# xDeepFM tower: rows transposed into PSUM as well, products with one factor in PSUM, triples over three banks

**Trace summary.** How to read it: one execution, slowest core, us unless ns; L and a number is a source line. 1 busy time by engine, 2 the same in 40 slices (tenths; PEclk the granted TensorE clock), 3 DMA queues, 4 the chain that set the end, 5 groups by cost and what they waited for, 6 DMA issues and landing times.

```text
span 188.6 us, 3486 instructions
## 1 busy us (share of the span) xinstructions
PE 155.3 (82%) x1274; PEld 149.7 (79%) x1274; DVE 106.7 (57%) x357; ACT 96.7 (51%) x218; POOL 118.4 (63%) x111
## 2 busy tenths in 40 slices
PE   6699995439999993259999961999999529999995
PEld 6599983349999993159999960999999419999983
DVE  1782899599980595588009928940396479200010
ACT  2189989916979011117992111379901206995011
POOL 5877778887887788777777877777788710000000
PEclk9999998556999999958999999589999997999999
DMA  6950000000000000110010001010000000000000
GB/s 144 388 181 16 14 14 7 14 7 16 7 10 14 16 10 10 12 16 12 12 17 14 7 10 16 12 12 14 14 7 8 12 7 0 0 0 2 0 3 0
DMA packets 5342, 5.08 MB, mean 27 GB/s; under 512 B 2353, under 2 KB 4529, under 8 KB 5330
## 3 DMA queue, kind: packets, MB, share of 16 engines
q0 software_dynamic: 3360, 1.72, 6.1%
q1 hardware_dynamic: 1906, 3.15, 4.8%
q10 hardware_dynamic: 64, 0.07, 0.1%
HBM read 4.93 MB, written 0.00 MB: 26 GB/s over the span
## 4 chain that ended last, share of the span: by engine, by line
POOL 61%; issue 17%; PE 16%; DMA 3%; POOLq 1%; DVE 1%; ACT 1%; DVEq 0%
POOL emb L277 61%; PE tri_ps L606 7%; PE z_ps L618 5%; DMA emb<-in_tbl,idx 1%; DMA idx<-in_ids 1%; PE h_ps L648 1%; PE tri_ps L648 1%; POOLq L107 1%; PE h_ps L666 1%; PE tri_ps L666 0%; PE h_ps L628 0%; DVE diag L239 0%; PE y_ps L676 0%; PE h_ps L623 0%; ACT h_sb L793 0%
## 5 line engine op out<-in xcount | busy, mean ns | idle before, releaser
L277 POOL DMA_INDIRECT emb<-in_tbl,idx x104 | 117.0, 1125 | 32.3 <-issue 31.4
L606 PE MATMUL tri_ps<-diag,pairs 128*112 128x108 f32 (+1 forms) x512 | 57.8, 282 | 11.8 <-DVE diag L239 11.8
L606 PEld LDWEIGHTS tri_ps<-diag,pairs 128*112 128x112 f32 (+1 forms) x512 | 57.3, 197 | 12.6 <-issue 12.6
L756 ACT COPY triples<-tri_ps 112x352 f32<-112x352 f32 (+1 forms) x64 | 49.7, 849 | 23.2 <-PE tri_ps L606 23.0
L338 DVE TENSOR_TENSOR pairs<-emb_t 128x384 f32<-128x384 f32 (+13 forms) x108 | 49.6, 615 | 0.1
L618 PE MATMUL z_ps<-triples,fold 106*128 106x128 f32 (+1 forms) x352 | 40.0, 275 | 0.0
L618 PEld LDWEIGHTS z_ps<-triples,fold 106*128 106x128 f32 (+1 forms) x352 | 39.6, 192 | 0.0
L364 DVE STREAM_TRANSPOSE emb_t<-emb 128x448 f32<-128x448 f32 (+2 forms) x12 | 5.6, 466 | 40.9 <-DMA emb<-in_tbl,idx 40.9
L239 DVE COPY diag<-emb_t 32x288 f32<-32x288 f32 (+2 forms) x42 | 16.7, 398 | 0.7
L772 ACT ACTIVATE z_sb<-z_ps,b2x 128x128 f32<-128x128 f32 x4 | 1.5, 368 | 26.4 <-PE z_ps L618 26.4
L505 DVE TENSOR_SCALAR h_sb<-tri_ps,vec_sb 128x128 f32<-128x128 f32 x2 | 0.6, 346 | 21.8 <-PE tri_ps L648 21.8
(11 more groups left out here) (95 smaller groups left out, 125.1 us busy)
## 6 DMA issues: line engine op xcount, KB each, us to landing
emb<-in_tbl,idx POOLq DMA_INDIRECT x104, 2.4
wt_sb<-in_W_top SPq DMA_DIRECT2D x2, 512.0 KB, 8.1
w_sb<-in_L_rec_W SPq DMA_DIRECT2D x1, 768.0 KB, 5.7
w_sb<-in_L_rec_W SPq DMA_DIRECT2D x1, 576.0 KB, 6.7
w_sb<-in_L_rec_W SPq DMA_DIRECT2D x1, 338.0 KB, 4.3
w_sb<-in_L_rec_W SPq DMA_DIRECT2D x1, 320.0 KB, 7.3
idx<-in_ids SPq DMA_DIRECT2D x1, 52.0 KB, 2.3
dense_sb<-in_dense_ctx ACTq DMA_DIRECT2D x1, 32.0 KB, 2.2
```

What stands on the lines that cost most here:

```text
L277: nc.gpsimd.indirect_dma_start(out=emb[:, t % 2, col:col + EMB], out_offset=None, in_=tables[f], in_offset=bass.IndirectOffsetOnAxis(ap=id ...
L606: last = nc.tensor.matmul(tri_ps[0:ROWS[t], run % BANKS, q * width:(q + 1) * width], pairs[:, s, START[t]:START[t + 1]], diag[:, s, :, :]. ...
L756: nc.scalar.copy(dst[:, r * PER_BANK:(r + 1) * PER_BANK, :, :], tri_ps[0:ROWS[t], run % BANKS, 0:PER_BANK * GROUPS * THIRD].rearrange("p ( ...
```

**Starting point.**

- median of 3 runs: 190.97 us (190.38 to 193.04)
- profiled execution, its own time: 190.4 us
- its span: 188.6 us
- TensorE (PE) busy: 155.3 us, 82%
- VectorE (DVE) busy: 106.7 us, 57%
- ScalarE (ACT) busy: 96.7 us, 51%
- GpSimd (POOL) busy: 118.4 us, 63%
- chain that ended last: POOL 61%, issue 17%, PE 16%, DMA 3%, rest under 3%
- mean granted TensorE clock: 0.919 of full speed

**Reference program.**

```python
e = jnp.stack([tbl_f[ids[:, f]] for f in range(26)], axis=1)   # 512 x 26 x 32
x1 = einsum('bik,bjk,hij->bhk', e, e, W1) + b1                  # H1 = 128
x2 = einsum('bik,bjk,hij->bhk', x1, e, W2) + b2                 # H2 = 128
z = sum(concatenate([x1, x2], axis=1), axis=-1)                 # 512 x 256
h = concatenate([z, dense_ctx], axis=1)                         # 512 x 272
h = maximum(h @ W_top1 + b_top1, 0)                             # 512
h = maximum(h @ W_top2 + b_top2, 0)                             # 256
y = h @ W_top3                                                  # 512 x 1
```

**Modification.** VectorE transposes each part of the gathered rows twice: into `emb_ps`, two new PSUM banks, and into `emb_t` in SBUF as before. Every product of pairs takes its broadcast factor from `emb_ps` and the other from `emb_t`; the product with one becomes a copy from `emb_ps`. VectorE's copies into the diagonal read `emb_ps`; ScalarE's still read `emb_t`. The banks come from `tri_ps`, which has three in place of four, and from the tower, where z and h2 share one bank and z1 and y another; groups of transposes rotate over three tower banks with waits for their copies.

```diff
@@ -15,7 +15,7 @@
 TILES = BATCH // P
 GROUPS = P // EMB
 SLOTS = P // GROUPS
-BANKS = 4
+BANKS = 3
 PER_BANK = 4
 RUNS = SLOTS // PER_BANK
 
@@ -157,10 +157,10 @@
         y_sb = sb("y_sb", [1, BATCH])
 
         tri_ps = ctx.enter_context(nc.psum_tensor("tri_ps", [P, BANKS, 512], fp32))
-        z_ps = ctx.enter_context(nc.psum_tensor("z_ps", [P, 512], fp32))
+        zh_ps = ctx.enter_context(nc.psum_tensor("zh_ps", [P, 512], fp32))
+        zy_ps = ctx.enter_context(nc.psum_tensor("zy_ps", [P, 512], fp32))
         h1_ps = ctx.enter_context(nc.psum_tensor("h1_ps", [P, 512], fp32))
-        h2_ps = ctx.enter_context(nc.psum_tensor("h2_ps", [P, 512], fp32))
-        y_ps = ctx.enter_context(nc.psum_tensor("y_ps", [P, 512], fp32))
+        emb_ps = ctx.enter_context(nc.psum_tensor("emb_ps", [P, 2, 512], fp32))
 
 
         ids_in = sem("ids_in")
...
@@ -206,12 +207,13 @@
         y_ready, y_used = sem("y_ready"), sem("y_used")
         y_out = sem("y_out")
 
-        z1_ps = h2_ps[:, TOP2:TOP2 + P]
+        z_ps, h2_ps = zh_ps[:, 0:P], zh_ps[:, 2 * P:2 * P + TOP2]
+        z1_ps, y_ps = zy_ps[:, 0:P], zy_ps[:, P:2 * P]
 
 
         h1_dve_ps, h2_dve_ps = tri_ps[:, 0, :], tri_ps[:, 1, :]
 
-        tower_ps = [z_ps, h1_ps, h2_ps, y_ps]
+        tower_ps = [zh_ps, h1_ps, zy_ps]
         WARM_UP = 16
         W1S_BANK, W1Q_BANK = range(2)
         FOLD_BANK = 2
@@ -232,11 +234,16 @@
                 parts += [(BELOW_AT, w1m_row)]
             return parts
 
-        def spread_diag(copy, spread_groups, first, stop):
+        def in_psum(first, stop):
+
+            bank, base = (0, 0) if first < SPLIT else (1, SPLIT)
+            return emb_ps[:, bank, (first - base) * SLOTS:(stop - base) * SLOTS]
+
+        def spread_diag(copy, spread_groups, first, stop, placed):
 
             for g in spread_groups:
                 rows = slice(EMB * g, EMB * (g + 1))
-                last = copy(diag[rows, :, g, first:stop], emb_t[rows, first:stop, :].rearrange("p f s -> p s f"))
+                last = copy(diag[rows, :, g, first:stop], placed[rows].rearrange("p (f s) -> p s f", s=SLOTS))
             return last
 
         block = ctx.enter_context(nc.Block())
@@ -328,6 +335,9 @@
             nc.vector.memset(fold_t[HIGH][:, :, 0:N_HIGH], 0.0)
             nc.vector.memset(stacked[:], 0.0).then_inc(zeroed, 1)
 
+            def factor(j, n):
+                return in_psum(j, j + 1).unsqueeze(1).broadcast_to([P, n, SLOTS])
+
             def rows_of(at, n):
                 return pairs[:, :, at:at + n].rearrange("p s r -> p r s")
 
@@ -335,9 +345,11 @@
                 for j in js:
                     at, i = pairs_with(j)
                     n_i = min(j, FIELDS - 1) + 1 - i
-                    last = nc.vector.tensor_tensor(
-                        rows_of(at, n_i), emb_t[:, i:i + n_i, :],
-                        emb_t[:, j:j + 1, :].broadcast_to([P, n_i, SLOTS]), ALU.mult)
+                    if j == ONE:
+                        last = nc.vector.tensor_copy(
+                            rows_of(at, n_i), in_psum(i, i + n_i).rearrange("p (f s) -> p f s", s=SLOTS))
+                        continue
+                    last = nc.vector.tensor_tensor(rows_of(at, n_i), emb_t[:, i:i + n_i, :], factor(j, n_i), ALU.mult)
                 return last
 
             def multiply_base():
@@ -346,7 +358,7 @@
                 for j in range(BASE):
                     row = at + pairs_with(j)[0]
                     nc.vector.tensor_tensor(rows_of(row, j + 1), emb_t[:, 0:j + 1, :],
-                                            emb_t[:, j:j + 1, :].broadcast_to([P, j + 1, SLOTS]), ALU.mult)
+                                            factor(j, j + 1), ALU.mult)
 
             def multiply_middle():
 
@@ -354,18 +366,21 @@
                 for j in range(SPLIT, MID_STOP):
                     row, n_i = at + pairs_with(j)[0], j + 1 - SPLIT
                     nc.vector.tensor_tensor(rows_of(row, n_i), emb_t[:, SPLIT:j + 1, :],
-                                            emb_t[:, j:j + 1, :].broadcast_to([P, n_i, SLOTS]), ALU.mult)
+                                            factor(j, n_i), ALU.mult)
 
             def place_fields(n, part, and_diag=True):
 
                 first, stop = PARTS[part]
                 for f in range(first, stop):
                     dve.wait_ge(emb_in[f], 16 * (n + 1))
+                nc.vector.transpose(in_psum(first, stop), emb[:, n % 2, first * EMB:stop * EMB]).then_inc(emb_placed, 1)
                 nc.vector.transpose(emb_t[:, first:stop, :].rearrange("p f s -> p (f s)"),
                                     emb[:, n % 2, first * EMB:stop * EMB]).then_inc(emb_ready, 1)
+                dve.wait_ge(emb_placed, len(PARTS) * n + part + 1)
                 dve.wait_ge(emb_ready, len(PARTS) * n + part + 1)
                 if and_diag:
-                    return spread_diag(nc.vector.tensor_copy, range(GROUPS if n else BY_DVE), first, stop)
+                    return spread_diag(nc.vector.tensor_copy, range(GROUPS if n else BY_DVE), first, stop,
+                                       in_psum(first, stop))
 
             def multiply_low(n):
 
@@ -385,7 +400,7 @@
                     dve.wait_ge(tri_ready, RUNS * 2 * n)
 
                 if n:
-                    spread_diag(nc.vector.tensor_copy, range(GROUPS), 0, SPLIT)
+                    spread_diag(nc.vector.tensor_copy, range(GROUPS), 0, SPLIT, in_psum(0, SPLIT))
 
             def multiply_high(n):
 
...
@@ -554,7 +569,10 @@
             pe.wait_ge(dense_in, 16)
             pe.wait_ge(dense_w_in, 16)
             for m in range(TOP1 // P):
-                nc.tensor.matmul(tower_ps[m][:, 0:(TILES - 1) * P], wt1d_sb[:, m * P:(m + 1) * P],
+                if m >= len(tower_ps):
+
+                    pe.wait_ge(dense_used, m - len(tower_ps) + 1)
+                nc.tensor.matmul(tower_ps[m % len(tower_ps)][:, 0:(TILES - 1) * P], wt1d_sb[:, m * P:(m + 1) * P],
                                  dense_sb[:, 0:(TILES - 1) * P], start=True, stop=True).then_inc(dense_ready, 1)
 
             def transpose_group(bank, t, a, b):
@@ -569,8 +587,11 @@
             pe.wait_ge(zeroed, 1)
             for g, (a, b) in enumerate(EARLY_GROUPS):
 
-                pe.wait_ge(dense_used, g + 1)
-                transpose_group(tower_ps[g], HIGH, a, b).then_inc(early_ps, 1)
+                pe.wait_ge(dense_used, TOP1 // P)
+                if g >= len(tower_ps):
+
+                    pe.wait_ge(early_used, g - len(tower_ps) + 1)
+                transpose_group(tower_ps[g % len(tower_ps)], HIGH, a, b).then_inc(early_ps, 1)
 
             pe.wait_ge(dense_used, TOP1 // P)
             pe.wait_ge(early_used, len(EARLY_GROUPS))
...
@@ -684,7 +705,10 @@
             pe.wait_ge(added, HIGH_ADDED)
             pe.wait_ge(low_used, len(LOW_GROUPS))
             for g, (a, b) in enumerate(HIGH_GROUPS):
-                transpose_group(tower_ps[g], HIGH, a, b).then_inc(high_ps, 1)
+                if g >= len(tower_ps):
+
+                    pe.wait_ge(high_used, g - len(tower_ps) + 1)
+                transpose_group(tower_ps[g % len(tower_ps)], HIGH, a, b).then_inc(high_ps, 1)
             make_triples(0, HIGH, range(RUNS // 2, RUNS))
 
             pe.wait_ge(high_used, len(HIGH_GROUPS))
@@ -706,6 +730,9 @@
 
         @block.scalar
         def _(act):
+            def in_sbuf(first, stop):
+                return emb_t[:, first:stop, :].rearrange("p f s -> p (f s)")
+
             act.dma_start(dense_sb[:], dense).then_inc(dense_in, 16)
             act.dma_start(wt1d_sb[:], wt1[2 * H:2 * H + DENSE, :]).then_inc(dense_w_in, 16)
 
...
@@ -803,17 +830,17 @@
             for g, (a, b) in enumerate(EARLY_GROUPS):
                 act.wait_ge(early_ps, g + 1)
                 nc.scalar.copy(fold[0:ROWS[HIGH], HIGH, a:b, :].rearrange("p l h -> p (l h)"),
-                               tower_ps[g][0:ROWS[HIGH], 0:(b - a) * H]).then_inc(early_used, 1)
+                               tower_ps[g % len(tower_ps)][0:ROWS[HIGH], 0:(b - a) * H]).then_inc(early_used, 1)
 
             act.wait_ge(cleared, 2)
             act.wait_ge(emb_ready, 1)
-            spread_diag(nc.scalar.copy, range(GROUPS), 0, SPLIT)
+            spread_diag(nc.scalar.copy, range(GROUPS), 0, SPLIT, in_sbuf(0, SPLIT))
             for g, (a, b) in enumerate(LOW_GROUPS):
                 if g == LOWEST_GROUPS:
 
                     for part in (1, 2):
                         act.wait_ge(emb_ready, part + 1)
-                        last = spread_diag(nc.scalar.copy, range(BY_DVE, GROUPS), *PARTS[part])
+                        last = spread_diag(nc.scalar.copy, range(BY_DVE, GROUPS), *PARTS[part], in_sbuf(*PARTS[part]))
                     last.then_inc(diag_shared, 1)
                 act.wait_ge(low_ps, g + 1)
                 nc.scalar.copy(fold[0:ROWS[LOW], LOW, a:b, :].rearrange("p l h -> p (l h)"),
```

(11 more changed lines are left out.)

**Outcome.** New time over old: 0.9277, so faster.

The changed kernel takes 177.89 us (median of 4 runs, 177.09 to 178.15) beside 191.51 us for the kernel before in the same comparison. The ratio over the single runs is 0.9277, with a 95% interval of 0.9201 to 0.9353. The profiled execution has a span of 175.9 us, where it was 188.6.

The account below looks back on a forecast made before the run. The prediction took GpSimd's issues of the gathers to bind the kernel. It summed 190.97 - 10 - 1 + 0.3 + 0.5 to about 180.8 us, rounded to 180.5 for steadier granted clock, range 176.5 to 186.

Parts of the forecast that it names:

- the stalls: GpSimd's gather issues beside VectorE's products: one PSUM factor was to give back about 2.5 us per tile, 10 us in four.
- TensorE's 11.8 us of waiting before the triples: TensorE's waits for a diagonal: it could follow the earlier rows that far, so nearly all 10 us reach the last tile.
- a steadier clock: Granted clock of the whole kernel: the sum of about 180.8 us was rounded to 180.5 for it.
- The cause of the stall: Gather issues in the loop: 3.94 us beside products with both operands in SBUF, 0.94 beside a sum with one in PSUM.
- the 18.2 us of stall: All 104 gather issues on GpSimd: 117.0 us measured against 98.8 us undisturbed at 0.95 each, 18.2 too many.
- the fold sums of the preparation: Sums in the preparation that keep both operands in SBUF: the other 8 us of stall were left to them.
- the products would also get shorter: VectorE's fourteen lower products: to fall from 6.67 to about 4 us, off the path in the loop.
- relieve the preparation: Preparation before the loop: shorter products were to save perhaps 1 us there.
- the doubled transposes: Twelve added VectorE transposes: only the last small one, about 0.3 us, was to delay the last diagonal.
- three banks in place of four: Fewer PSUM banks: to cost perhaps 0.5 us in the preparation.

**Why the prediction was right, and where it was off.**

The main cause of the measured gain (191.51 to 177.89 us) is that GpSimd's issues of the indirect gathers are no longer stalled by VectorE's products of pairs: their sum fell from 117.0 to 104.1 us, 12.9 us, and the profiled span fell by 12.7. With the products' operand in PSUM alone taken back to SBUF, the issues took 115.8 us and the kernel 189.13. The prediction said this, with 180.5 us and a range of 176.5 to 186; it gave 10 us to the stalls where 12.9 came.

- **What binds.** It was said that the gathers bind the kernel and that time saved on them reaches the end as far as TensorE's 11.8 us of waiting before the triples allows. The last issue starts at 137.87 us, in place of 150.72, and the last diagonal ends 12.7 us earlier. TensorE still waits there, 1.4 us in the last tile and 3.7 in all three, so the gathers bind still. More was passed on than the 8.1 us that these waits lost, because TensorE also reached the last tile sooner. Its triples of the three later tiles took 41.0 us in place of 44.1, most of it in one tile: with a wait of 0.8 us before it in place of 3.4, its granted clock was 1.00, the higher of its two levels all through, and not 0.80, and its triples took 12.8 us and not 15.4. One wait in the dense layers fell from 2.9 to 1.4 us, since VectorE had ended its copies into the diagonal 1.8 us sooner. The preparation ended 0.3 us earlier. The prediction allowed 0.3 us for a steadier clock and took the 11.8 us of waiting as the most that TensorE could follow; the clock and the wait in the dense layers gave more.
- **The cause of the stall.** It was read from two places of one timeline: an issue of 3.94 us beside products with both operands in SBUF, one of 0.94 us beside a sum with an operand in PSUM. That was thin ground, for the sum lasts from 146.42 to 147.11 us and the issue begins at 146.97, so the two overlap by 0.14 us. The chip bears the reading out all the same. With the factor put back into SBUF, the copy that had replaced the product with one a product again, and all else of the change kept, the issues took 115.8 us and the kernel 189.13 us. With the two sources exchanged, so that the range of fields came from PSUM and the factor from SBUF, it took 177.97 us and the issues 104.4. With the diagonal's copies put back to SBUF it took 177.47 us. So it is the products with two SBUF operands that stall the issues, and not the broadcast; the copies have at most a small part, 0.4 us of issues in that last kernel. How long the stall is does not follow from VectorE's busy time: beside 5.7 us of the thirteen upper products of a tile the issues lost only about 0.7 us, beside 6.7 us of the fourteen lower ones 2 to 3.3.
- **Two SBUF inputs against GpSimd.** The Trainium skill, page "SBUF — State Buffer", section "Who interferes with whom", says that a VectorE instruction with two SBUF inputs contends with a GpSimd instruction that reads SBUF, and that one with at most one SBUF input, outside the 2-port performance modes, does not. The runs agree, with up to 3.94 us for an issue against 0.94. The same section of the Trainium skill tells of a probe in which `tensor_tensor` did not stall a DMA, and infers a reason for it. Here it did stall the issues, of gathers that take their indices from SBUF, and the measurement decides.
- **The term that was too small.** The prediction gave the products 10 us of the 18.2 us of stall, scaled from a single pass, and left 8 us to the fold sums of the preparation. The runs show 12.9 us gained and about 6 us left. The term was too small for every tile: up to 61 us the excess of the issues over 0.945 us each fell from 8.9 to 5.8 us, 3.0 us for the first tile, and the other 10 us came in three later stretches, 3.3 us each and not 2.5. The one pass had shown 3.0 us at a single issue; the shorter stalls around it (1.28 us just before it, and 1.32 and 1.16 beside the upper products of a tile) were not counted.
- **The step that was wrong.** The prediction said that the products would also get shorter, the fourteen lower ones from 6.67 to about 4 us, because a sum with a PSUM operand took only 0.69 us for 512 elements, and that this would relieve the preparation by 1 us. They took 6.61 us. That sum writes neighbouring elements; the products write elements 872 bytes apart. With `pairs` laid out so that products write neighbours, 384 elements took 0.55 us in place of 0.91. The comparison was made between two instructions that differ in their writes, and the wrong one of the differences was held to be the cause. It cost little, for VectorE does not bind in the loop. TensorE starts the last triples of the preparation at 54.83 us in place of 55.17, so 0.3 us came of the 1 us, net of what the fewer banks cost there.
- **The costs.** For the doubled transposes 0.3 us was given. From the landing of the last rows to the end of the last diagonal it now takes 1.75 us, in place of 1.33, so 0.4 us more: the second transpose and slower copies from PSUM (1.08 for 0.89 us). For three banks in place of four, and fewer in the tower, 0.5 us was given. TensorE does have two new waits, 0.8 us in the preparation for a copy out of a tower bank and 0.2 us for the copies of triples, but nothing of them reaches the time: the kernel with everything but the products' PSUM operands took 189.13 us beside 190.47 before.

**What to carry to other kernels.**

When a gather's issues on GpSimd bind, lay their timeline over VectorE's and look at which VectorE instructions stand beside the long ones; if those take two SBUF operands, moving either one to PSUM can be worth more than making the instruction faster. Take the size of the stall from the long issues themselves, all of them and in every tile, and not from VectorE's busy time. Before scaling a duration from another instruction, compare its write step as well as its sources. A layout that spares one engine a stride hands it to the reader of the buffer, so price that reader first.

**What the runs showed of the hardware.**

- An undisturbed issue of a gather of 128 rows took 0.94 us, with 0.30 us to the next. Beside 6.7 us of fourteen back-to-back products with two SBUF operands the stall spread differently from tile to tile: over issues of 1.23, 1.55 and 2.09 us in one tile, of 1.28 and 3.94 us in another, and of 1.17 and 3.39 us with the factor put back into SBUF. In the kernel before, the longest ended about 0.7 us behind the last product in each of the three later tiles.
- VectorE's writes of single fp32 elements 872 bytes apart cost 0.90 us for 384 elements, against 0.55 us for neighbouring ones, whether the operand count was one or two. TensorE's weight loads took 280 ns with elements 128 bytes apart, 186 ns with neighbouring ones. The Trainium skill, page "SBUF — State Buffer", section "Door 1: The DMA port swizzle", says that an access which crosses to another 16-byte line pays a penalty; that section gives no figure for either engine, and both measurements agree with it in kind.
- Copies of fp32 from SBUF to SBUF into the diagonal, 32 partitions wide and read with a step, held up the issues little: 104.5 against 104.1 us with the PSUM source, and at most 1.16 us for an issue beside them. In the kernel before, two issues beside them took 1.32 us, for which no run isolates the cause.
